# Sending half of the key-tile transposes of four units in eight through the DMA engines

**Profiler page.** The page is one execution under the profiler, slowest core; times in us unless marked ns, Lnnn a source line. Parts: engine busy times, 40 slices in busy tenths (PEclk is TensorE's granted clock), DMA queues, the critical chain, the costliest instruction groups (busy, mean ns, idle before and its releaser), DMA issues.

```text
span 205.4 us, 4193 instructions; the slowest of 8 cores (202.8 to 205.4 us)
## 1 busy us (share of the span) xinstructions
PE 193.6 (94%) x1584; PEld 148.9 (72%) x1584; DVE 141.6 (69%) x291; ACT 150.1 (73%) x280; POOL 61.3 (30%) x111
## 2 busy tenths in 40 slices
PE   8599799999999999999999999999999999999980
PEld 8366598876776776777777777757786776799970
DVE  0134968598998898799786848979667761261683
ACT  2133678898998999989997699999779893111462
POOL 1237492659400090051030002212900134421000
PEclk9999999999999999999999999999999999999997
DMA  4879999999899300000000000000399300000033
GB/s 97 111 193 223 226 189 240 214 238 232 154 279 231 111 0 3 0 0 3 0 3 0 2 2 3 0 0 3 84 296 311 129 3 0 3 0 0 2 105 102
DMA packets 9219, 19.47 MB, mean 95 GB/s; under 512 B 2192, under 2 KB 3664, under 8 KB 9072
## 3 DMA queue, kind: packets, MB, share of 16 engines
q0 software_dynamic: 3968, 10.16, 21.6%
q1 hardware_dynamic: 4368, 8.13, 15.3%
q10 hardware_dynamic: 864, 0.92, 1.6%
HBM read 12.52 MB, written 1.05 MB: 66 GB/s over the span
## 4 chain that ended last, share of the span: by engine, by line
PE 72%; ACT 10%; DVE 7%; DMA 7%; issue 1%; ACTq 0%; SPq 0%; DVEq 0%
PE bank L893 23%; PE pv L881 12%; PE scores L906 12%; PE bank L803 7%; ACT ring L523 5%; DMA wqk_sb<-wqk_dram 4%; PE scores L915 4%; PE bank L768 3%; PE bank L783 3%; DMA k_stack<-parts 3%; PE pv L756 2%; ACT probsT L508 2%; DVE ring L651 2%; PE bank L756 2%; DVE stats L725 1%
## 5 line engine op out<-in xcount | busy, mean ns | idle before, releaser
L651 DVE CUSTOM_DVE_ANT_0 ring<-scores,mask 128x1024 f32<-128x1024 f32 x64 | 77.2, 1211 | 3.9 <-PE scores L906 3.6
L893 PE MATMUL bank<-ident,ring 128*128 128x128 f32 x512 | 77.6, 277 | 0.4 <-ACT ring L523 0.2
L523 ACT ACTIVATE ring<-ring,low 128x1024 f32<-128x1024 f32 x64 | 73.7, 1151 | 4.6 <-DVE low L651 4.5
L893 PEld LDWEIGHTS bank<-ident,ring 128*128 128x128 f32 x512 | 59.6, 141 | 20.8 <-issue 12.6
L906 PE MATMUL scores<-k_stack,q_stack 128*128 128x512 f32 x128 | 58.9, 474 | 1.6 <-DMA k_stack<-parts 1.5
L508 ACT ACTIVATE probsT<-bank 128x512 f32<-128x512 f32 x64 | 38.1, 596 | 9.6 <-PE bank L893 7.8
L675 DVE COPY probsT<-bank 128x512 f32<-128x512 f32 x42 | 28.9, 688 | 11.5 <-PE bank L893 11.2
L881 PE MATMUL pv<-probsT,v_rows 128*32 128x256 f32 x512 | 34.1, 385 | 0.1
L906 PEld LDWEIGHTS scores<-k_stack,q_stack 128*128 128x128 f32 x128 | 23.7, 190 | 2.7 <-DVE low L651 2.2
L383 POOL TENSOR_TENSOR guard<-sums,recip 128x8 f32<-128x8 f32 x8 | 1.6, 205 | 75.9 <-DVE recip L684 75.9
L881 PEld LDWEIGHTS pv<-probsT,v_rows 128*32 128x32 f32 x512 | 13.7, 109 | 13.3 <-issue 7.3
(11 more groups left out here) (94 smaller groups left out, 220.0 us busy)
## 6 DMA issues: line engine op xcount, KB each, us to landing
q_stack<-adjT_dram POOLq DMA_DIRECT2D x4, 512.0 KB, 7.3
k_stack<-adjT_dram POOLq DMA_DIRECT2D x4, 512.0 KB, 12.6
mask<-adj_dram POOLq DMA_DIRECT2D x6, 256.0 KB, 8.4
k_stack<-k_parts SPq DMA_DIRECT2D x8, 128.0 KB, 4.8
k_stack<-k_parts POOLq DMA_DIRECT2D x8, 128.0 KB, 4.2
rows<-x_dram SPq DMA_DIRECT2D x1, 1024.0 KB, 11.6
xT_sb<-xT_dram SPq DMA_DIRECT2D x3, 256.0 KB, 6.2
q_stack<-parts SPq DMA_DIRECT2D x8, 96.0 KB, 4.0
```

The costliest lines, as they stand in the source:

```text
L523: act.activation(ring[:, e % RING, :], ring[:, e % RING, :], ACT.Exp, bias=low[:, e:e + 1], scale=-1.0, accum_out=sums[:, e // OCT % 2, e ...
L651: nc.vector.tensor_tensor_reduce(ring[:, e % RING, :], scores[:, e % 2, :], mask[:, query_tile(e), :], -SCALE, 3e38, ALU.add, ALU.min, low ...
L893: mm = nc.tensor.transpose(banks[bank][:, c * P:(c + 1) * P], ring[:, t % RING, k * P:(k + 1) * P], ident[:, :])
```

**Timings so far.**

| | kernel before |
|---|---|
| median of 3 runs | 206.86 us |
| profiled execution, its time | 207.51 us |
| its span on the slowest core (all cores) | 205.4 us (202.8 to 205.4) |
| TensorE matmul busy | 193.6 us (94%) |
| ScalarE busy | 150.1 us (73%) |
| VectorE busy | 141.6 us (69%) |
| GpSimd busy | 61.3 us (30%) |
| key-tile transposes (L893) | 512 matmuls, 77.6 us busy |
| copies of turned tiles: L508, L512 (ScalarE), L675 (VectorE) | 64 of 596 ns, 22 of 603 ns, 42 of 688 ns |
| exponential (L523), mask and minimum (L651) | 64 of 1151 ns, 64 of 1211 ns |
| DMA busy share, 0 to 70 us | 0.4 to 0.9 or more |
| DMA busy share, 72 to 138 us, and 138 to 164 us | 0.0, and 0.3 to 0.9 (the `edges` loads) |
| median time to landing of an `edges` load of 512 KB | 7.3 us (into q_stack), 12.6 us (into k_stack) |

**Computes.**

```python
q, k, v = (split_heads(x @ W.T + b) for W, b in ((Wq, bq), (Wk, bk), (Wv, bv)))   # 8 heads of 32
scores = jnp.einsum('bhqd,bhkd->bhqk', q, k) / np.sqrt(32)
scores = jnp.where((adj == 0)[None, None], -jnp.inf, scores)
attn = jax.nn.softmax(scores, axis=-1)
out = jnp.einsum('bhqk,bhkd->bhqd', attn, v).transpose(0, 2, 1, 3).reshape(b, n, 256)
x = _layernorm(x + out @ Wo.T + bo)
deg = adj.sum(axis=1)
x = _layernorm(x + deg[None, :, None] * (x @ Wi.T + b1) + jnp.einsum('ij,bjo->bio', adj, x @ Wj.T))
```

**Patch.** In the octets from unit 24 on, the first four of eight units (24 to 27, 32 to 35, 40 to 43, 48 to 51 and 56 to 59, 20 units) have only the first four key tiles transposed by TensorE. The other four go, as pairs of 16-bit halves, through a DMA transpose issued by SP from `ring` into `blocks` (the memory of xT_sb). Four plain DMAs for each pair of units then bring the low and high halves together into `words` (the memory of k_parts1), and GpSimd copies them, interleaved, into `probsT` (`join`). VectorE waits for the transpose before it refills a ring slot, and TensorE waits for the joins before the second half of `multiply`. `ACT_BOTH` keeps only four early units. Apart from that, the first late piece of the queries is projected ahead of the spreads at the start, and the value projection uses moving operands 256 wide, for both groups of heads at once.

```diff
@@ -43,7 +44,10 @@
-ACT_BOTH = (0, 1, 3, 16, 25, 28, 31, 32, 36, 40, 41, 42, 44, 47, 48, 55, 56, 57, 59, 60, 62, 63)
+XBAR_FROM, XBAR_UNITS = 24, 4
+BLOCK = P // 2
+BLOCKS = N // 2 // BLOCK
+ACT_BOTH = (0, 1, 3, 16)
@@ -71,6 +74,16 @@
 MLP_STEPS, HIGH_STEPS, LOW_STEPS, OWN_STEPS = ((39, 39), (41, 42)), (40, 42), (40, 42), (41, 42)
+def by_xbar(t):
+    return t >= XBAR_FROM and t % OCT < XBAR_UNITS
+def halves_on_pe(t):
+    return 1 if by_xbar(t) else 2
@@ -90,7 +103,7 @@
         if 0 <= u - LAG < UNITS:
-            uses += [("turn", 2 * (u - LAG)), ("turn", 2 * (u - LAG) + 1)]
+            uses += [("turn", 2 * (u - LAG) + half) for half in range(halves_on_pe(u - LAG))]
         if u == 1:
@@ -144,7 +157,7 @@
         k_stack = [sb(f"k_stack{g}", [P, HG, N], F32R) for g in range(G)]
-        v_rows = [sb(f"v_rows{g}", [P, NT, P]) for g in range(G)]
+        v_rows = sb("v_rows", [P, NT, G, P])
         mask = sb("mask", [P, NT, N], BF16)
@@ -196,10 +209,21 @@
         first_k_banks, first_q_bank = [scores[:, 1, 0:HALF], scores[:, 1, HALF:HALF + QUARTER], scores[:, 0, HALF:HALF + QUARTER]], scores[:, 0, 0:QUARTER]
-        v_banks = [banks[place("v", i)[0]] for i in range(len(V_PIECES))]
-        q_banks = [pv] * (len(Q_PIECES) - 1) + [banks[place("q", len(Q_PIECES) - 1)[0]]]
+        v_banks = [banks[place("v", i)[0]] for i in range(len(V_STEPS))]
+        q_banks = [first_k_banks[2], pv, pv, banks[place("q", len(Q_PIECES) - 1)[0]]]
         first_adj = [x1T[:, t, :, :].rearrange("p c n -> p (c n)").bitcast(BF16) for t in range(2)]
         mlp_banks = [banks[place("mlp", t)[0]] for t in range(NT)]
+        blocks = xT_sb[:, :, :, :].rearrange("p i c n -> p (i c n)").bitcast(U16).rearrange("p (s m u n) -> p s m u n", s=2, m=BLOCKS, u=2)
+        words = k_parts1[:, :, :].rearrange("p a n -> p (a n)").bitcast(U16).rearrange("p (s h m u n) -> p s h m u n", s=2, h=2, m=BLOCKS // 2, u=2)
+        def xbar_pair(t):
+            return (t - XBAR_FROM) // OCT * (XBAR_UNITS // 2) + t % OCT // 2
+        def xbar_units(o):
+            return max(0, o - XBAR_FROM // OCT + 1) * XBAR_UNITS
@@ -250,6 +276,10 @@
         stats2_made, moments2_made, eps_ready, std_made, rstd2_made, normed2 = (sem(n) for n in ("stats2_made", "moments2_made", "eps_ready", "std_made", "rstd2_made", "normed2"))
+        def crossings(t):
+            return sum(by_xbar(n) and n % RING == t % RING for n in range(t + 1))
@@ -336,6 +366,35 @@
+            def cross(t):
+                slot = xbar_pair(t) % 2
+                sp.wait_ge(probs_made, t + 1)
+                if xbar_pair(t) >= 2:
+                    sp.wait_ge(gathered[slot], xbar_pair(t) // 2 * 64)
+                sp.dma_start_transpose(blocks[:, slot, :, t % 2, :], ring[:, t % RING, HALF:N].bitcast(U16)).then_inc(crossed[t % RING], 16)
+            def gather_words(n, t):
+                slot = n % 2
+                for unit in (t, t + 1):
+                    sp.wait_ge(crossed[unit % RING], crossings(unit) * 16)
+                if n >= 2:
+                    sp.wait_ge(joined, 2 * (n - 1))
+                for part in range(2):
+                    for h in range(2):
+                        sp.dma_start(words[part * BLOCK:(part + 1) * BLOCK, slot, h, :, :, :], blocks[h:P:2, slot, part:BLOCKS:2, :, :]).then_inc(gathered[slot], 16)
+            for h in range(HG):
+                wait_stacked(sp, 1, h)
+            sp.wait_ge(q_made, len(Q_PIECES))
+            sp.wait_ge(v_made, len(V_STEPS))
+            for first in range(XBAR_FROM, UNITS, OCT):
+                for t in range(first, first + XBAR_UNITS):
+                    cross(t)
+                for t in range(first, first + XBAR_UNITS, 2):
+                    gather_words(xbar_pair(t), t)
             for first, end in LAST_GROUPS:
@@ -407,6 +466,16 @@
+            def join(o, pair):
+                t = OCT * o + 2 * pair
+                n = xbar_pair(t)
+                pool.wait_ge(gathered[n % 2], (n // 2 + 1) * 64)
+                for i in range(2):
+                    pool.wait_ge(pv_made, t + i - OCT + 1)
+                    pool.tensor_copy(turned_place(t + i, 1).bitcast(U16).rearrange("p k (n h) -> p k n h", h=2),
+                                     words[:, n % 2, :, :, i, :].rearrange("p h k n -> p k n h")).then_inc(joined, 1)
             guard_cols(0)
@@ -416,12 +485,17 @@
                 scale_bias(p)
+                if p < PAIRS - 1:
+                    join(2 * p + 3, 0)
                 deviation(p)
                 if p < PAIRS - 1:
+                    join(2 * p + 3, 1)
                     guard_cols(2 * p + 3)
                 bias_x1(p)
+                if p < PAIRS - 2:
+                    for pair in range(2):
+                        join(2 * p + 4, pair)
                 if p == 1:
                     pool.wait_ge(scored, UNITS - OCT)
@@ -481,8 +555,8 @@
             high_part(1)
+            late_high_part(0)
             keep_first_k(0)
-            late_high_part(0)
             high_part(2)
@@ -577,11 +651,10 @@
-                g, half = V_PIECES[i]
                 dve.wait_ge(v_made, i + 1)
                 dve.wait_ge(wv_in, 2 * 16)
-                nc.vector.tensor_tensor(v_rows[g][:, 4 * half:4 * half + 4, :], v_banks[i][:, :].rearrange("p (t n) -> p t n", t=4),
-                                        bv_sb[:, g * P:(g + 1) * P].unsqueeze(1).broadcast_to([P, 4, P]), ALU.add).then_inc(v_kept, 1)
+                nc.vector.tensor_tensor(v_rows[:, 2 * i:2 * i + 2, :, :].rearrange("p t g n -> p t (g n)"), v_banks[i][:, :].rearrange("p (t n) -> p t n", t=2),
+                                        bv_sb[:, :].unsqueeze(1).broadcast_to([P, 2, D]), ALU.add).then_inc(v_kept, 1)
@@ -633,9 +706,9 @@
             low_part(1)
+            late_low_part(0)
             dve.wait_ge(first_q_spread, 1)
             nc.vector.tensor_copy(q_stack[0][:, 0, 0:QUARTER], first_q_bank).then_inc(first_q_kept, 1)
-            late_low_part(0)
             low_part(2)
@@ -648,6 +721,8 @@
                         dve.wait_ge(mask_made, query_tile(e) + 1)
+                    if e >= RING and by_xbar(e - RING):
+                        dve.wait_ge(crossed[e % RING], crossings(e - RING) * 16)
                     nc.vector.tensor_tensor_reduce(ring[:, e % RING, :], scores[:, e % 2, :], mask[:, query_tile(e), :], -SCALE, 3e38,
@@ -668,7 +743,7 @@
                 t = u - LAG
-                if 0 <= t < UNITS and t not in ACT_BOTH:
+                if 0 <= t < UNITS and t not in ACT_BOTH and not by_xbar(t):
@@ -759,19 +834,19 @@
-                g, half = V_PIECES[i]
                 pe.wait_ge(*free_of(bank_before("v", i)))
...
                     pe.wait_ge(wv_in, 2 * 16)
-                for t in range(4):
+                for t in range(2):
                     for c in range(DC):
-                        mm = nc.tensor.matmul(v_banks[i][:, t * P:(t + 1) * P], xT_sb[:, 2 * half + t // 2, c, t % 2 * P:(t % 2 + 1) * P], wv_sb[:, c, g * P:(g + 1) * P],
+                        mm = nc.tensor.matmul(v_banks[i][:, t * D:(t + 1) * D], xT_sb[:, i, c, t * P:(t + 1) * P], wv_sb[:, c, :],
                                               start=(c == 0), stop=(c == DC - 1))
...
-                pe.wait_ge(*((lo_made, (2, len(QK_PIECES))[i]) if i < 2 else free_of(bank_before("q", i)) if i == len(Q_PIECES) - 1 else (q_lo_made, i)))
+                if i > 0:
+                    pe.wait_ge(*((lo_made, len(QK_PIECES)) if i == 1 else free_of(bank_before("q", i)) if i == len(Q_PIECES) - 1 else (q_lo_made, i)))
                 project(q_banks[i], *Q_PIECES[i]).then_inc(q_made, 1)
@@ -822,7 +897,7 @@
                 if i == 6:
-                    pe.wait_ge(q_lo_made, 1)
+                    pe.wait_ge(lo_made, 2)
                 project(piece_banks[i], *QK_PIECES[i]).then_inc(qk_made, 1)
@@ -849,16 +924,18 @@
                 pe.wait_ge(lo_made, i + 1)
+                if n == 2:
+                    pe.wait_ge(q_lo_made, 1)
                 spread("k", first_k_banks[n], first, end).then_inc(first_k_spread, 1)
...
             piece(1)
+            project_late(0)
             pe.wait_ge(eye_made, 3)
...
             spread("q", first_q_bank, 0, QUARTER).then_inc(first_q_spread, 1)
-            project_late(0)
             first_quarter(2, 0)
@@ -870,15 +947,18 @@
                 if first == 0:
-                    for t in range(2 * OCT * (o + 1) - BANKS, 2 * OCT * (o + 1)):
-                        pe.wait_ge(*free_of(("turn", t)))
+                    last = {place("turn", 2 * t + half)[0]: 2 * t + half for t in range(OCT * o, OCT * (o + 1)) for half in range(halves_on_pe(t))}
+                    for use in last.values():
+                        pe.wait_ge(*free_of(("turn", use)))
                     if o > 0:
                         pe.wait_ge(attn_made, o)
-                    if o < G:
-                        pe.wait_ge(v_kept, 2 * o + 2)
+                    if o == 0:
```

(11 more changed lines are left out.)

**Outcome.** Slower: a run takes 4.6% more time than it did.

The changed kernel takes 216.46 us (median of 4 runs, 215.76 to 228.76) against 206.86 us (4 runs, 206.23 to 206.89): a ratio of 1.046, 95% interval 1.041 to 1.052. It is slower by some 9.6 us.

The account below looks back on a forecast made before the run. TensorE was taken to set the pace from about 66 to 171 us; 206.9 us, less 7.0 for transposes taken off it, plus 1.0 lost in the last octet, gave 200.9 us, range 198.5 to 209.0.

Parts of the forecast that it names:

- to lose about 1 us in the last, where the edge loads run beside them: Last octet: DMA transposes fit in most octets but lose about 1 us here, beside the edge loads.
- the landing time of an ordinary copy in full queues: Copies of 128 KB inside SBUF landed in 4.8 us with full queues; cited for whether transposes land in time.
- The saving: TensorE, five octets: four units each lose one transpose group of 0.35 us, 20 x 0.35 = 7.0 us.
- The packet price as the way to lose: DMA transposes at 61 ns per 256-byte packet: 3.9 us each, 5 us stall per octet, about 225 us; slower 0.26.
- The other side: Strongest case for a slower kernel: transposes stall 5 us in each of five octets, about 225 us; slower 0.26.
- the 5.9 us that the ring was reckoned to allow: Four ring slots at 2.2 us a unit, less about 2.9 us for mask and exponential, leave each transpose 5.9 us.
- The top of the range: Whole kernel: upper end of the forecast time, 209.0 us, in a range from 198.5 us.
- The small terms: GpSimd joins, 1.5 to 2.5 us each; reordering at the start and wide value operand, half a microsecond either way.

**Why the prediction was wrong.**

It forecast 200.9 us, and the kernel took 216.5 us.

**The main cause of the outcome.** In the last octet the DMA transposes of units 56 to 59 are issued while GpSimd's eight edge loads bring 4 MB through the same DMA engines. They landed in 12.8 to 17.9 us (median of the four on each core), and in up to 19.2 us, where before the last octet the medians were 3.3 to 3.6 us. The ring has four slots, so VectorE, then TensorE, stood still for 9 to 11 us: from the start of unit 60's mask step to that of unit 63's it took 18.8 us in place of 8.1 us. With the edge loads cut from 4 MB to 0.5 MB and all else kept, the stall was gone, and the loss had become a gain, at 0.987 of the kernel before (0.981 to 0.993). With the last octet turned by TensorE, and the full loads, the ratio was 0.980 (0.977 to 0.983).

**The step that failed: "to lose about 1 us in the last, where the edge loads run beside them".** The collision was named and sized at 1 us; it cost about 11 us over three units, and 1 us more behind them. The prediction gave no sum for that 1 us; the nearest figure in it is the landing time of an ordinary copy in full queues, 4.8 us for 128 KB. But that copy goes in rows of 4 KB, and a transpose moves 256 bytes at a time. The packets under 512 bytes rose from 2,192 to 23,952, which is 1,088 for each of the 20 transposes. While both queues have work, they get equal numbers of packets through, 541 of the edge loads (1.95 MB) and 542 of SP's queue (0.14 MB) from 154 to 160 us on core 5. From this I estimate 1,088 / 542 x 6 = 12 us for a transpose beside the loads, close to the 12.8 us measured on that core. Plain copies of the same bytes, put in place of the last four transposes, bear it out: in runs of 256 bytes they landed as late, in 15.3 us (core 5), and in runs of 2 KB in 8.6 us.

**A second step behind it, not in the prediction at all: the copies and joins behind the transposes.** I had given them no time of their own. When the edge loads were issued only after the last transposes had landed, those were fast (3.0 to 3.2 us) and the stall over three units was gone, but on core 5 one of the copies that gather the halves then landed 13.65 us after its issue, TensorE waited 6.6 us for the joins, and the kernel still took 212.0 us. In the changed kernel itself these copies stand behind the late transposes on the slowest core, with 7.35 us for the last of them. The whole chain of the last octet has to clear the loads, or not be there.

**What came on top behind the stall.** The clock of TensorE was 1.00 before the stall; on the slowest core it was at 0.50, the 1.2 GHz level, from 160 to 175 us, though work had come back at 166.7 us, and at 0.96 in the next 5 us. On that core sixteen multiplies took 1.94 us at 173.0 us, and 32 of them 1.93 us at 178.7 us. From unit 63 to the end the changed kernel took 41.4 us (43.1 on the slowest core) where it had taken 40.3. That is not the clock alone: on the slowest core TensorE also waited 1.0 us for the joins there, and with the edge loads cut to 0.5 MB, no stall, and the clock at 1.00 on the core read, this stretch took 42.3 us. How the extra time splits between the two is not shown.

**The saving: right in kind, somewhat small.** A group of transposes was priced at 0.35 us of TensorE's time, 7.0 us for 20 units. Sixteen of these, in four octets, should give 5.6 us by this; 4.2 us were measured from unit 24 to unit 60. TensorE was then busy 17.0 to 17.2 us of 17.5 on the slowest core, not 17.4 to 17.5. The missing 1.4 us is not VectorE's wait for the transposes: on the two cores where it had none up to 140 us (2 and 6) the saving was 3.7 and 3.6 us, and on the four where it waited 0.8 to 2.3 us (1, 3, 5 and 7) it was 4.6 to 4.8. The traces show another wait: from 72 to 150 us TensorE stood 1.4 to 1.5 us in all, on every core, until ScalarE had copied turned tiles out of PSUM, and on the four even cores 0.8 us more for `rows`; core 5 of the kernel before shows no wait of TensorE from 75 to 157 us. That this makes up the missing part is read from the traces; no run tested it. The last octet's 1.4 us never came, even on nearly idle queues.

**The packet price as the way to lose: not what happened.** The other side was argued from 3.9 us for each transpose in every octet, and 225 us. In the first four octets they landed in 3.0 to 5.8 us, inside the 5.9 us that the ring was reckoned to allow, and VectorE waited at most 2.3 us for them in all. The packets were as small as feared, and it mattered only next to another queue's load. The top of the range, 209.0 us, had no case behind it with one octet stalled and the rest sound.

**The small terms.** A join took 1.16 us, less than the estimate of 1.5 to 2.5, and GpSimd had the room. The start and the wide value operand were put at half a microsecond either way; alone they gave 1.001 (0.997 to 1.006), no measurable difference.

**What to carry to other kernels.**

A transfer with a deadline has to be priced at the moment of the heaviest other load, not on the idle queues of most of the kernel: look for the stretch in which both are due, count the packets of both queues there and not only the bytes, and leave the deadline work out of it. Here it is the last of five octets, and leaving that alone turns a kernel 4.6% slower into one 2.0% faster. Where such transfers can't be kept apart, longer runs are the better neighbour: 8.6 us in place of 15.3 us here, though the copies behind them gave that gain back. And the end of a pipeline is a bad place for a long chain, since no later work fills its waits.

**What the runs showed of the hardware.**

Two queues that both have work share the DMA engines by number of packets, not by bytes. From 156 to 160 us, on the seven cores where the edge loads still ran, the queue with 4 KB packets and the queue with 256-byte packets got 273 and 274 through on the one with the fewest (core 1) and 384 and 383 on the one with the most (core 2). With 2 KB packets in place of the 256-byte ones it was 286 and 278 from 154 to 158 us on core 5.

An issue can block its engine. A DMA transpose of 128 x 1,024 two-byte elements held SP 1.2 us as a rule, and one in the last octet 13.6 us on the slowest core. Plain copies in 256-byte runs, whose issue took 0.6 us, held it up to 9.7 us on core 5, and in 2 KB runs never over 0.5 us. So small packets beside another queue's load delay not only their own transfer but all that the engine would issue next:

```profile
L375 SPq DMA_TRANSPOSE xT_sb<-ring x20: 1216/1226/13623, 75.0 to 152.2; - x20
```

```profile
L376 SPq DMA_DIRECT2D xT_sb<-ring x4: 593/594/9699, 142.7 to 150.8; - x4
```

```profile
L376 SPq DMA_DIRECT2D xT_sb<-ring x4: 464/476/491, 143.6 to 151.8; - x4
```

The three lines are minimum, median and maximum in ns of an issue: the changed kernel, then 256-byte and 2 KB runs. That the time grows while the queue is full is how I read it; no row shows the queue's depth.
